# Last layer: the choice as a mask inside the up product, the down product in three rounded passes

**Trace summary.** One profiled execution on the slowest core, in us unless ns is written; L12 is line 12 of the kernel. 1 busy time (PEld: TensorE's weight loads), 2 busy tenths in 40 slices (PEclk: granted clock), 3 DMA queues, 4 the chain that ended last, 5 costly groups with the idle time before them and its releaser, 6 DMA issues. The chain is left out here.

```text
span 808.0 us, 15050 instructions
## 1 busy us (share of the span) xinstructions
PE 671.6 (83%) x5000; PEld 519.3 (64%) x5001; DVE 503.1 (62%) x1142; ACT 316.5 (39%) x544; POOL 257.5 (32%) x282
## 2 busy tenths in 40 slices
PE   1458999999999988732998999998838899999986
PEld 1346766667676665421787888887727677777764
DVE  3557789888889756227565444445425777777551
ACT  2235756648485564313222222221013443343430
POOL 2241424324242431026580000056045344443210
PEclk9988999999999998655999999999958999999996
DMA  8392101010500000004960000094010011110000
GB/s 213 109 350 81 28 1 40 0 39 13 182 8 7 15 2 14 1 26 125 327 234 19 26 26 26 26 337 124 14 46 14 27 39 39 39 40 26 27 14 13
DMA packets 50823, 55.27 MB, mean 68 GB/s; under 512 B 19264, under 2 KB 46816, under 8 KB 48992
## 3 DMA queue, kind: packets, MB, share of 16 engines
q1 hardware_dynamic: 41184, 30.86, 12.5%
q0 software_dynamic: 7200, 23.07, 8.5%
q10 hardware_dynamic: 2400, 0.84, 0.5%
HBM read 39.30 MB, written 15.47 MB: 68 GB/s over the span
## 5 line engine op out<-in xcount | busy, mean ns | idle before, releaser
L1506 PE MATMUL eps<-high_w,ehT_high 128*128 x152 | 62.6, 412 | 15.8 <-DVE ehT_low L1446 12.7
L1454 DVE TENSOR_TENSOR act_rows<-act_rows,eps 128x512 f32<-128x512 f32 x38 | 26.1, 688 | 78.7 <-PE eps L1508 59.1
L812 DVE TENSOR_REDUCE qs<-ps_att 128x4 fp32r<-128x1024 f32 (+1 forms) x48 | 57.1, 1220 | 16.4 <-PE ps_att L1012 16.4
L1507 PE MATMUL eps<-low_w,ehT_high 128*128 x152 | 61.1, 402 | 0.0
L1508 PE MATMUL eps<-high_w,ehT_low 128*128 x152 | 60.9, 401 | 0.0
L1267 POOL TENSOR_TENSOR low_w<-raw_w,high_w 128x1024 fp32r<-128x1024 f32 x18 | 43.0, 2422 | 30.7 <-DMA raw_w<-in_L_ffn_expert_wv 17.1
L432 POOL TENSOR_TENSOR qk<-rope_a,rope_b 128x512 f32<-128x512 f32 x16 | 23.1, 1441 | 89.2 <-DVE rope_b L802 89.2
L1375 ACT ACTIVATE act_rows<-eps 128x512 f32<-128x512 f32 x38 | 22.8, 600 | 71.2 <-PE eps L1508 71.1
L577 ACT ACTIVATE probs<-ps_att 128x1024 f32<-128x1024 f32 x48 | 47.8, 1028 | 7.2 <-PE ps_att L1034 7.0
L818 DVE RECIPROCAL y_rec<-ps_att 128x256 f32<-128x256 f32 x16 | 28.1, 1757 | 29.0 <-PE ps_att L1060 28.6
L1506 PEld LDWEIGHTS eps<-high_w,ehT_high 128*128 128x128 f32 x152 | 29.3, 193 | 24.8 <-issue 18.3
(11 more groups left out here) (316 smaller groups left out, 1916.8 us busy)
## 6 DMA issues: line engine op xcount, KB each, us to landing
slots<-zeros SPq DMA_DIRECT2D x1, 8576.0 KB, 28.3
high_w<-in_L_ffn_expert_wv POOLq DMA_DIRECT2D x6, 1024.0 KB, 9.2
raw_w<-in_L_ffn_expert_wv POOLq DMA_DIRECT2D x6, 1024.0 KB, 13.3
high_w<-in_L_ffn_expert_proj POOLq DMA_DIRECT2D x3, 1024.0 KB, 6.5
raw_w<-in_L_ffn_expert_proj POOLq DMA_DIRECT2D x3, 1024.0 KB, 8.7
rows<-slots SPq DMA_DIRECT2D x19, 128.0 KB, 2.0
slots<-out_rows SPq DMA_DIRECT2D x19, 128.0 KB, 1.7
ctx_in<-in_ctx SPq DMA_DIRECT2D x8, 256.0 KB, 2.7
```

The costliest lines, as they stand in the source:

```text
L812: nc.vector.tensor_reduce(minus, ps_att[half][:, :, :].rearrange("p b (i k) -> p b i k", k=w), AX.X, ALU.max, negate=True).then_inc(s_max[ ...
L1506: nc.tensor.matmul(to, hT_high[lane][:, cc, :], high_w[:, these], start=cc == 0, stop=False)
L1507: nc.tensor.matmul(to, hT_high[lane][:, cc, :], low_w[:, these], start=False, stop=False)
```

**Old kernel.**

| | before |
|---|---|
| median of three runs | 807.5 us |
| the profiled execution's own time | 809.92 us |
| span of the profile | 808.0 us |
| TensorE busy | 671.6 us (83%) |
| VectorE busy | 503.1 us (62%) |
| ScalarE busy | 316.5 us (39%) |
| GpSimd busy | 257.5 us (32%) |
| last layer, in the trace | from about 589 us on |
| granted TensorE clock, 640 to 780 us | 1.00 |
| granted TensorE clock, 780 to 808 us | 0.74 |

**Task.**

```python
def _L1_ffn_ref(x, Wg, ln_scale, ln_bias, W1, b1, W2, b2):
    xt = x.reshape(Bs * Ts, Ds)                       # 8 * 256 tokens, D 256
    top1 = jnp.argmax(xt @ Wg.T, axis=-1)             # E 8
    xhat = (xt - mu) * jax.lax.rsqrt(var + LN_EPS)
    def body(y, p):
        h = gelu((xhat * s_e + b_e) @ w1 + bb1)       # H 64, exact gelu
        out = h @ w2 + bb2
        mask = (top1 == eid)[:, None].astype(out.dtype)
        return (y + mask * out, None)
```

**Patch.** The spread choice, with a large constant less the same constant, is added into the up product ahead of Gelu, so that hidden units of the other experts come out as zero. The up product comes behind the choice and behind the queries. Hidden units and down weights are split into a rounded high part and the remainder, and the down product is taken as high*high, high*low and low*high; the bias is one pass of 40 rows, whose rows 0 to 7 and 32 to 39 carry its two parts. The weights are split once, after the fourth period.

```diff
         def _(pool):
+            nc.gpsimd.memset(hot[:, :, :, :], 0.0)
+            nc.gpsimd.memset(bias_parts[:, :].bitcast(F32), 0.0).then_inc(hot_cleared, 1)
...
+            def second_low():
+                pool.wait_ge(down_high, 1)
+                low_part(down_parts, w["down"][:, :, :]).then_inc(down_low, 1)
...
-            pipeline(pool, period, product_low, gate_low, up_low)
+            pipeline(pool, period, product_low, gate_low, up_low, second_low)
...
+            def second_high():
+                act.wait_ge(w["loaded"], w["n_loads"])
+                nc.scalar.copy(down_parts[0][:, :, :], w["down"][:, :, :]).then_inc(down_high, 1)
...
             def gelu(s):
                 act.wait_ge(up_ps, done(s))
+                act.wait_ge(m_done, free(s))
...
                 last.then_inc(hid_done, 1)
+                act.wait_ge(hid_done, done(s))
+                act.wait_ge(d_ps, free(s))
+                nc.scalar.copy(hid_parts[0][:, :, :], hid[:, :, :]).then_inc(hid_cast, 1)
...
+                work(m, q_turned)
                 work(x, gelu)
-                work(m, q_turned)
...
-            pipeline(act, period, None, None, up_high)
+            pipeline(act, period, None, None, up_high, second_high)
...
-                nc.vector.tensor_tensor(hot[:, :, :], tie[:, :, :], tops, ALU.is_equal).then_inc(hot_step, 1)
+                dve.wait_ge(oT_ps, free(s))
+                for ch in range(CH):
+                    last = nc.vector.tensor_scalar(hot[:, ch, 0:2, 0:E1], tie[:, ch, :].unsqueeze(1).to_broadcast([P, 2, E1]),
+                                                   best[:, ch:ch + 1], None, ALU.is_equal)
+                last.then_inc(hot_step, 1)
...
-            def chosen(s):
-
-                dve.wait_ge(hid_done, done(s))
-                dve.wait_ge(k_ps, done(s))
-                nc.vector.tensor_tensor(hid[:, :, :], hid[:, :, :], ps_moe[:, 0:2, :].rearrange("p b (j n) -> p (b j) n", n=T),
-                                        ALU.mult).then_inc(m_done, 1)
+            def hidden_low(s):
+
+                dve.wait_ge(hid_cast, done(s))
+                nc.vector.tensor_tensor(hid_parts[1][:, :, :], hid[:, :, :], hid_parts[0][:, :, :].bitcast(F32),
+                                        ALU.subtract).then_inc(m_done, 1)
...
-                work(x, chosen)
                 work(f, in_stats)
+                work(x, hidden_low)
                 work(h, mix)
...
             def experts_ready():
                 pe.wait_ge(ready, 3)
                 pe.wait_ge(biased, 1)
                 pe.wait_ge(low_made, 3)
+                pe.wait_ge(down_low, 1)
+                pe.wait_ge(bias_split, 1)
+                pe.wait_ge(hot_cleared, 2)
...
             def up(s):
                 pe.wait_ge(o_done, free(s))
                 pe.wait_ge(zT_low, done(s))
+                pe.wait_ge(oT_done, done(s))
                 for j in range(G):
+                    to = ps_moe[:, 2 + j // 2, (j % 2) * T:(j % 2 + 1) * T]
+                    nc.tensor.matmul(to, pick[:, j * P:(j + 1) * P], hotTb[:, :], start=True, stop=False)
                     for cc in range(CC):
-                        last = in_parts(ps_moe[:, 2 + j // 2, (j % 2) * T:(j % 2 + 1) * T],
-                                        lambda n: up_parts[n][:, cc, j * P:(j + 1) * P], lambda n: zT_parts[n][:, cc, :],
-                                        cc == 0, cc == CC - 1)
+                        last = in_parts(to, lambda n: up_parts[n][:, cc, j * P:(j + 1) * P], lambda n: zT_parts[n][:, cc, :],
+                                        False, cc == CC - 1)
...
             def down(s):
-                pe.wait_ge(m_done, done(s))
+                pe.wait_ge(hid_cast, done(s))
                 for ch in range(CH):
                     to = ps_moe[:, 2, ch * C:(ch + 1) * C]
                     for j in range(G):
-                        nc.tensor.matmul(to, hid[:, j, ch * P:(ch + 1) * P], w["down"][:, j, :], start=j == 0, stop=False)
-                    last = nc.tensor.matmul(to, hotT[:, ch * P:(ch + 1) * P], w["down_b"][:, :], start=False, stop=True)
+                        nc.tensor.matmul(to, hid_parts[0][:, j, ch * P:(ch + 1) * P], down_parts[0][:, j, :], start=j == 0, stop=False)
+                        nc.tensor.matmul(to, hid_parts[0][:, j, ch * P:(ch + 1) * P], down_parts[1][:, j, :], start=False, stop=False)
+                    nc.tensor.matmul(to, hotT[:, ch * P:(ch + 1) * P], bias_parts[:, :], start=False, stop=False)
+                    pe.wait_ge(m_done, done(s))
+                    for j in range(G):
+                        last = nc.tensor.matmul(to, hid_parts[1][:, j, ch * P:(ch + 1) * P], down_parts[0][:, j, :],
+                                                start=False, stop=j == G - 1)
                 last.then_inc(d_ps, 1)
...
                 work(m, turn_u)
-                work(x, up)
+                work(h, turn_probs, 0)
                 work(x, turn_choice)
-                work(h, turn_probs, 0)
                 work(h, turn_probs, 1)
                 work(m, queries)
-                work(x, choices)
+                work(x, up)
                 work(h, attention)
                 work(m, gate)
                 work(x, down)
```

More of the change, by code:

```diff
@@ L67 @@
 MASKED = -1e30
+SHUT = 2.0 ** 40
 IDENT, MASK, MASK_T, BEFORE, COS, SIN = 0, P, 2 * P, 3 * P, 4 * P, 4 * P + CH * HD
@@ L112, in constants @@
     for e in range(E1):
-        c[e, PICK + e * FH:PICK + (e + 1) * FH] = 1.0
+        c[e, PICK + e * FH:PICK + (e + 1) * FH] = SHUT
+    c[E1, PICK:PICK + E1 * FH] = -SHUT
     c[:, TIE0:TIE0 + E0] = E0 - np.arange(E0)
@@ L1576, in memory_layer @@
         up_b = sb("up1_b", [P, G])
-        pick = sb("pick", [E1, G * P], BF16)
+        pick = sb("pick", [E1 + 1, G * P], BF16)
+        down_parts = [sb("down1_" + part, [P, G, C], F32R) for part in ("high", "low")]
+        BIAS_ROWS = QUAD + E1
+        bias_parts = sb("down1_b_parts", [BIAS_ROWS, C], F32R)
+        bias_high = sb("down1_b_high", [BIAS_ROWS, C], F32R)
         slot_now = sb("slot_here", [P, CH], I32)
@@ L1607, in memory_layer @@
         tie = sb("ctie", [P, CH, E1])
-        hot = sb("chot", [P, CH, E1])
-        hotT = sb("hotT", [E1, T])
-        hotTb = sb("hotTb", [E1, T], BF16)
+        hot = sb("chot", [P, CH, QUADS, QUAD])
+        hotT = sb("hotT", [BIAS_ROWS, T], F32R)
+        hotTb = sb("hotTb", [E1 + 1, T], BF16)
         hid = sb("hid", [P, G, T])
+        hid_parts = [sb("hid_" + part, [P, G, T], F32R) for part in ("high", "low")]
         out_rows = sb("cout", [P, CH, C])
@@ L1623, in memory_layer @@
         biased = sem("biased")
+        hot_cleared = sem("hot_cleared")
+        down_high, down_low, bias_cast, bias_split = sem("down_high"), sem("down_low"), sem("bias_cast"), sem("bias_split")
         held = sem("held")
@@ L1632, in memory_layer @@
             signal(n) for n in "l_ps l_step p_done pT_ps pT_act pT_dve h_ps mix_step".split()]
-        (z_step, z_rstd, z_done, zT_ps, zT_done, zT_low, c_ps, hot_step, oT_ps, oT_done, up_ps, hid_done, k_ps, m_done, d_ps, o_done, stored) = [
+        (z_step, z_rstd, z_done, zT_ps, zT_done, zT_low, c_ps, hot_step, oT_ps, oT_done, up_ps, hid_done, hid_cast, m_done, d_ps, o_done, stored) = [
             signal(n) for n in (
-                "z_step z_rstd z_done zT_ps zT_done zT_low c_ps hot_step oT_ps oT_done up_ps hid_done k_ps m_done d_ps o_done stored").split()]
+                "z_step z_rstd z_done zT_ps zT_done zT_low c_ps hot_step oT_ps oT_done up_ps hid_done hid_cast m_done d_ps o_done stored").split()]
         def own_rows(tile, s):
@@ L1700, in _ @@
         def _(pool):
+            nc.gpsimd.memset(hot[:, :, :, :], 0.0)
+            nc.gpsimd.memset(bias_parts[:, :].bitcast(F32), 0.0).then_inc(hot_cleared, 1)
+            pool.wait_ge(hot_cleared, 1)
+            nc.gpsimd.memset(hot[:, :, 0, E1:E1 + 1], 1.0).then_inc(hot_cleared, 1)
             def gather(s):
@@ L1782, in up_high @@
             def up_high():
-                nc.scalar.copy(pick[:, :], g["consts"][0:E1, PICK:PICK + G * P]).then_inc(ready, 1)
+                nc.scalar.copy(pick[:, :], g["consts"][0:E1 + 1, PICK:PICK + G * P]).then_inc(ready, 1)
                 act.wait_ge(weighted, 1)
                 nc.scalar.copy(up_parts[0][:, :, :], up_w[:, :, :, :].rearrange("p c e h -> p c (e h)")).then_inc(high_made, 1)
+            def second_high():
+                act.wait_ge(w["loaded"], w["n_loads"])
+                nc.scalar.copy(down_parts[0][:, :, :], w["down"][:, :, :]).then_inc(down_high, 1)
             def u_turned(s):
@@ L1859, in up_bias, with bias_low @@
                 last.then_inc(biased, 1)
+            def bias_low():
+                dve.wait_ge(w["loaded"], w["n_loads"])
+                dve.wait_ge(hot_cleared, 2)
+                low_rows = slice(QUAD, QUAD + E1)
+                nc.vector.tensor_copy(bias_parts[0:E1, :], w["down_b"][0:E1, :])
```

(39 more changed lines are left out.)

**After the run.** Slower: a run takes 3.3% more time than it did.

The changed kernel takes 834.86 us (median of four runs, 831.80 to 835.16) where the kernel before, on the same chip, takes 807.75 us. The ratio is 1.033, with a 95% interval of 1.0301 to 1.036: slower by some 27 us.

A forecast was written before the change was run, and what follows sets the result against it. The prediction took TensorE to set the 22.05 us period before, with VectorE joining the loop after the change. It summed 807.5 + 8 (periods) + 9 (entry) + 2 (last period but one) - 3 (tail) to about 823 us, range 809 to 833.

The forecast's parts named there:

- the wait at the entry: Before the first full period: TensorE waits for the down weights' low part on GpSimd, +8.4 us, perhaps 1 us for clock.
- the way through VectorE: In each full period: later hidden units, rounding and subtraction delay VectorE's mix, so z is done at 700.95, not 698.95.
- The term for the tail: After the last turn of z: down product at half clock gets shorter, 2 to 4 us less, summed as -3.
- the term for the periods: Last layer's six full periods: each about 23.3 us instead of 22.05, +1.3 us each, +8 us.
- the mask and the up product, 28 passes or 3.4 us: In each full period, behind the queries: mask and up product take 3.4 us on TensorE, ending at 688.7.
- Its z, 2 us late: End of VectorE's way in a period: z done at 700.95 instead of 698.95, where TensorE turned it at 699.74.
- TensorE sheds 1.8 us a period: Down product with bias in each period: 26 passes, 3.1 us, instead of 4.9 us, so TensorE saves 1.8 us.
- VectorE becomes part of the loop: In the full periods: late z makes VectorE help set the period, about 23.3 us, and TensorE's saving is given back.
- The last period but one, +2 us: Last layer's last period but one: longer by about 2 us, as the up product waits for the choice.

**Why the prediction was wrong.**

It gave 823 us, 809 to 833; 834.86 were measured. The direction was right, and so were two of its reasons, the wait at the entry and the way through VectorE. The term for the tail had the wrong sign, and the term for the periods was too small.

**The main cause.** The up product was moved behind the choice, the turned probabilities and the queries. With this order alone, on the kernel before and with every pass as it was, the kernel took 825.69 us against 808.42 (ratio 1.0202, 95% interval 1.0148 to 1.0255), and six full periods took 142.05 us for 132.76, of the 143.29 that the changed kernel needs. The second cause is the wait at the entry to the loop, 8.8 us once: with it moved to the down product the stretch to the first turn of z was 42.26 us again, for 51.92. Of the whole time only 3.8 us came back by that, since the split then ran beside VectorE's choice and the first full period grew by 4.0 us. Putting the order back would not by itself give the time back either: the rounded down product alone, in the old order, took 826.36 us against 806.17.

**The entry, +8.4 us and perhaps 1 for the clock: right in size.** 8.8 us were measured. The cause was named by half: TensorE waits there for the low part of the down weights on GpSimd, but also for the split bias on VectorE, which alone held it for 6.1 us when the weights were split early.

**The period, 1.3 us longer, +8 us in six: 10.5 us.** The way that it named held: from the up product through Gelu, rounding, subtraction, mix and statistics to the next z, which is done 0.05 to 0.06 us before its turn in all six periods. The step that failed in it is "the mask and the up product, 28 passes or 3.4 us": they took 4.36 us. Passes of 9 rows between full ones start 0.21 us behind the pass ahead and are followed after 0.21 us, and full ones start 0.12 us apart. The queries were missed too: they began 6.6 us behind the turn of z on average, not 6.4, and took 1.6 us, not 1.4. Its z, 2 us late, was set against a turn at 699.74, the start of a piece of the chain of waits; on the timeline the turn starts at 699.58. Against this the way from the mix to the end of z took 7.2 us and not the 8.15 taken over from before, since a mixing step took 0.69 us instead of the 1.64 it had beside a GpSimd step. That the term still came within 2.5 us is partly luck: the two largest errors, 1.0 us each way, cancelled.

"TensorE sheds 1.8 us a period" failed as well. The down product with its passes of 40 rows came to 3.87 us, not 3.1, and the up product with its masks took 4.36 us, where up and masks had taken 3.47: TensorE shed 0.2 us. With those passes filled up to 128 rows the down product did take 3.08 us. The Trainium skill, page "TensorEngine Tiling (Array Packing)", section "Key Properties", says that a change of the tiling mode drains TensorE. Whether a pass of few rows is such a change is not shown by these runs; the gaps of 0.21 us on either side of 9 rows, gone at 128, would fit it.

**"VectorE becomes part of the loop": right for the changed kernel, where it is one of two.** VectorE waits 39.1 us in six periods for the rounded hidden units, and from there its z and TensorE's list end within 0.25 us of each other. When the passes of few rows were filled up, TensorE waited 0.8 us for z in every period and the six periods fell by 1.0 us only. The two halves of the change get there by different ways. With the order alone z was done 1.7 us before TensorE turned it, and the waits inside TensorE's list, 5.4 us for the probabilities and 2.5 us for the choice from the entry to the end, made the periods longer. With the down product alone rounded, in the old order (its weights split earlier, its bias pass of 128 rows), TensorE waited 2.0 us a period for z, and six periods took 140.00 us. So either half lengthens the period by itself, by 1.55 and by 1.2 us, and together by 1.75. That they don't add fits the later of the two ends setting the period; this is read from the waits and was not tried by itself.

**The last period but one, +2 us: 2.9 us.** Right in kind.

**The tail, 2 to 4 us shorter: 2.7 us longer. This is the term that carried the time out of the range.** It was put at -3 us and came to +2.7, the largest miss of all, and without these 5.7 us the time would have been about 829. The prediction counted the shorter down product, which came (6.2 us for 9.7). It left out that up waits for the choice there too, and begins 6.6 us behind the turn of z, for 3.3 before; and that up, now with passes of few rows, runs at half clock, 7.7 us for 4.4. In the kernel before the clock rose from 0.50 during up; in the changed kernel it was 0.50 from 808 to 826 us. With the passes filled up to 128 rows, up took 5.7 us and the tail 24.50, the length of before. With the order alone the tail was 27.73 us, with the down product alone 23.02. Why the clock stayed low is open. TensorE had idled 3.5 us ahead of the last turn of z, for 1.2 before, but with the filled passes it idled 4.1 us there and the clock rose during up all the same (0.64 over its last 2.7 us).

**Where the gain of the cheaper passes went.** Three rounded passes in place of float32 saved TensorE 1.1 us a period in the down product, and 0.9 us of it were spent on the mask passes inside up. Filling the rows took 1.0 us from masks and up, but in five of six periods the queries then ran at half clock or little above it and took about 1 us more. With the wait at the entry put off as well, the two periods whose queries ran at full clock took 22.41 and 22.94 us, the three others behind the first 23.65 to 23.97: short passes and a full clock nearly reach the 22.1 us of before, and don't go below it.

**What to carry to other kernels.**

When a product is moved in an engine's list, price what it had been covering: here 2.9 us of up hid three waits for other engines, and the move alone made the kernel 2% slower. When an engine's work is cut, look first at who arrives just behind it: z was ready 0.6 us before TensorE came for it, so little more than that could be kept of a saving in TensorE's list that leaves z where it is. Price the last pass through a pipeline by itself: the wait for the choice, 6.6 us behind the turn of z for 3.3, is paid there as well, and the clock can be another. When a one-time preparation is moved, every wait put at the same place has to go with it: with the weights split early, but not the bias, the entry fell from 51.92 to 49.67 us only.

**What the runs showed of the hardware.**

A pass of 9 or 40 rows between passes of 128 starts 0.20 to 0.21 us behind the pass before it and is followed after 0.21 to 0.32 us, where passes of 128 rows stand 0.12 us apart; with zeros up to 128 rows the gaps went, for bf16 and for rounded float32 alike. In the trace the weights of a mask pass of 9 rows, and those of the full pass behind it, begin to load as their pass starts (698.46 and 698.67), where those of full passes begin 0.12 us ahead.

A VectorE step of 16 columns that multiplies two tensors in SBUF took 3.67 us, where it took 0.17 to 0.44 in other periods, while GpSimd ran subtractions of 2.35, 1.27 and 1.26 us one behind the other, and ended 0.04 us behind the last. The Trainium skill, page "SBUF — State Buffer", section "SBUF: two separate sides", says that a VectorE instruction with two SBUF inputs and a GpSimd instruction that reads SBUF share a pair of ports, that the first to start holds it for the whole instruction and that the other one blocks. The trace agrees, and the wait lasted over three GpSimd instructions and not one.

TensorE's granted clock can fall in a steady loop: with the passes filled up to 128 rows, and a wait of 0.8 us for z in each full period, it was 0.93 over the six (stretches at the half level, 1.2 GHz), where it had been 0.99. The wait alone doesn't explain it: with the down product alone rounded, TensorE waited 2.0 us a period for z, and the clock was 0.97.
